# Scores of the second cross attention as 128 + 128 + 36 contraction rows, maxima in pairs, shift copied by ScalarE

## The edit

In the second cross attention alone, the 296 contraction rows of the three products (three times 96, and 8 of shift) are laid out anew. The first matmul of a half contracts 128 rows: the 96 of high by high and 32 of high by low; the second 128 rows: 64 of low by high and 64 of high by low; the third 36: the last 32 of low by high and the 4 shift rows of that half. The third matmuls of the two halves lie in rows 0 to 35 and 64 to 99 (tiles ctxC and QC) and are issued one behind the other, after the others of both halves. Copies by DMA bring the rows of context and queries to their places; the low queries are first written to a staging tile, QlS. Maxima are made for two slices of keys at a time, in both spare banks, and read by one reduce; the maxima go to TensorE in a tile with zeros between, by 8 small matmuls, and ScalarE copies the result, negated, to QC. The semaphores of the experts' loads are merged: expert 0 waits for its own, 1 and 2 for the loads up to 2, 3 to 5 for those up to 5, 6 to 8 for all. Pairs of semaphores in the first layer's self attention and feed-forward network are merged too (kv into ks, fu into fg; not shown).

```diff
@@ -50,6 +50,7 @@
 FF = 384
 FC = FF // P
 WBLK = 32
+SHR = 32
 EXPERTS, CAP, HID = 8, 160, 512
 HC = HID // P
 
...
@@ -187,6 +188,11 @@
         rinv = sb("rinv", [P, BLOCKS])
         m16 = sb("m16", [P, BLOCKS], F16)
 
+        mz = sb("mz", [P, 4 * BLOCKS], F16)
+        ctxC = sb("ctxC", [P, 2 * KPAD], F16)
+        QlS = pool32[:, 4608:8704].bitcast(F16)
+        QC = pool32[:, 9216:11264].bitcast(F16)
+
         tq = Qh[:, :].bitcast(F32)
         tl = Ql[:, :].bitcast(F32)
         tp = Ph[:, :].bitcast(F32)
...
@@ -259,6 +266,7 @@
                 self.tail = self.n < NCH
                 self.early = 2 if self.tail else 1
                 self.parts = 1 if self.tail else 2
+                self.paired = name == "x1"
                 self.krows = KM if mask == "keys" else KS
                 self.mrows = KM if mask == "keys" else CD
                 self.events = [[] for _ in range(B * self.n)]
...
             def room(self, g, steps):
 
                 if self.tail:
                     return 1
+                if self.paired:
+                    return 1 if g % self.n in (0, self.n - 4) and g else 2
                 if g % self.n == self.n - 4 or g and g % self.n == 0:
                     return 1
                 return 3 if steps == self.n else 4
...
@@ -318,9 +347,18 @@
             what, b, k = e
             o = t.bank(e)
             free, count = t.free(e)
-            if count > 1:
+            if t.paired:
+                for other in t.earlier[e]:
+                    pe.wait_ge(*t.free(other))
+            elif count > 1:
                 pe.wait_ge(free, count - 1)
-            if what == "max":
+            if what == "max" and t.paired:
+                j = k // 2
+                for s in range(2):
+                    k0, n = t.slices[k % 2 * 2 + s]
+                    ins = nc.tensor.matmul(MISC[s][:, 0:n], Qh[0:CD, b * ROWS + j * P:b * ROWS + (j + 1) * P],
+                                           ctxTh[0:CD, b * KPAD + k0:b * KPAD + k0 + n], start=True, stop=True)
+            elif what == "max":
                 j, s = divmod(k, t.ns)
                 k0, n = t.slices[s]
                 ins = nc.tensor.matmul(o[:, 0:n], Qh[0:t.mrows, b * ROWS + j * P:b * ROWS + (j + 1) * P],
@@ -331,7 +369,12 @@
                                            start=False, stop=True)
             elif what == "shift":
                 pe.wait_ge(sem("max_ready"), t.layer * B + b + 1)
-                ins = nc.tensor.transpose(o.bitcast(F16)[SHIFT:SHIFT + NSH, 0:P], m16[:, :], ident16)
+                for j in range(BLOCKS if t.paired else 0):
+                    r = slice(SHR + DH * (j // 4), SHR + DH * (j // 4) + 4)
+                    ins = nc.tensor.matmul(o[r, j % 4 * P:(j % 4 + 1) * P], mz[:, 4 * j:4 * j + 4], ident16,
+                                           start=True, stop=True)
+                if not t.paired:
+                    ins = nc.tensor.transpose(o.bitcast(F16)[SHIFT:SHIFT + NSH, 0:P], m16[:, :], ident16)
             elif what == "head":
                 ins = pe_head_T(pe, b, k, o)
             else:
...
@@ -340,6 +383,29 @@
                     at = (PACKS // 2 * k + c) * P
                     ins = nc.tensor.transpose(o[:, c * P:(c + 1) * P], flatO[:, at:at + P], ident)
             ins.then_inc(t.written(e)[0], 1)
+
+        def pe_packed(pe, g, half, parts):
+
+            t = att1
+            b, i = divmod(g, t.n)
+            k0, n = chunk(t.chunks[i])
+            o = PS[0:n, g % 2 * ROWS + half * HALF:g % 2 * ROWS + (half + 1) * HALF]
+            q = slice(b * ROWS + half * HALF, b * ROWS + (half + 1) * HALF)
+            at = slice(b * KPAD + k0, b * KPAD + k0 + n)
+            for part in parts:
+                if part == 2:
+                    r = slice(DH * half, DH * half + SHR + 4)
+                    ins = nc.tensor.matmul(o, ctxC[r, b % 2 * KPAD + k0:b % 2 * KPAD + k0 + n],
+                                           QC[r, b * HALF:(b + 1) * HALF], start=False, stop=True)
+                else:
+                    ins = nc.tensor.matmul(o, (ctxTh, ctxTl)[part][:, at], (Qh, Ql)[part][:, q],
+                                           start=(part == 0), stop=False)
+            return ins
+
+        def pe_packed_all(pe, g):
+            pe_packed(pe, g, 1, (0, 1))
+            pe_packed(pe, g, 0, (2,))
+            pe_packed(pe, g, 1, (2,)).then_inc(sem("x1_scores"), 1)
 
...
@@ -380,22 +446,30 @@
                 if i == t.n - 2:
                     pe.wait_ge(*t.free(("shift", b + 1, 0)))
                 pe.wait_ge(t.sem("exp"), g + 1)
-                pe_scores(pe, t, ahead, 0)
+                if t.paired and i == t.n - 2:
+                    pe.wait_ge(sem(f"cl{(b + 1) % 2}"), 32 * ((b + 1) // 2 + 1))
+                    pe.wait_ge(sem("moved1"), 16 * 5)
+                if t.paired:
+                    pe_packed(pe, ahead, 0, (0, 1))
+                else:
+                    pe_scores(pe, t, ahead, 0)
             for e in events[0:1]:
                 pe_misc(pe, t, e)
-            if ahead < B * t.n:
+            if ahead < B * t.n and t.paired:
+                pe_packed_all(pe, ahead)
+            elif ahead < B * t.n:
                 pe_scores(pe, t, ahead, 1).then_inc(t.sem("scores"), 1)
-            for e in events[1:2]:
+            for e in events[1:1 if t.paired else 2]:
                 pe_misc(pe, t, e)
             pe.wait_ge(t.sem("p_high"), g + 1)
             pe.wait_ge(t.sem("p_low"), g + 1)
             if i == 0 and b:
                 pe.wait_ge(t.sem("normed"), b)
             pe_out(pe, t, g, range(0, 4))
-            for e in events[2:3]:
+            for e in events[1 if t.paired else 2:2 if t.paired else 3]:
                 pe_misc(pe, t, e)
             pe_out(pe, t, g, range(4, BLOCKS)).then_inc(t.sem("out"), 1)
-            for e in events[3:]:
+            for e in events[2 if t.paired else 3:]:
                 pe_misc(pe, t, e)
 
...
@@ -456,9 +530,17 @@
             if t is not att0:
                 pe_busy(bank(0), 5)
             pe.wait_ge(*t.free(("shift", 0, 0)))
+            if t is att1:
+                pe.wait_ge(sem("ctx_b"), 16 * 4)
+                pe.wait_ge(sem("cl0"), 32)
+                pe.wait_ge(sem("moved0"), 16 * 5)
             for g in range(2):
-                pe_scores(pe, t, g, 0)
-                pe_scores(pe, t, g, 1).then_inc(t.sem("scores"), 1)
+                if t is att1:
+                    pe_packed(pe, g, 0, (0, 1))
+                    pe_packed_all(pe, g)
+                else:
+                    pe_scores(pe, t, g, 0)
+                    pe_scores(pe, t, g, 1).then_inc(t.sem("scores"), 1)
             if t is not att1:
                 pe.wait_ge(sem("ctx_nl"), B)
             for g in range(B * t.n):
...
@@ -503,7 +585,12 @@
             what, b, k = e
             act.wait_ge(*t.written(e))
             o = t.bank(e)
-            if what == "head":
+            if what == "shift":
+                for half in range(2):
+                    r = slice(SHR + DH * half, SHR + DH * half + 4)
+                    ins = nc.scalar.activation(QC[r, b * HALF:(b + 1) * HALF], o[r, :], ACT.Copy, scale=-1.0)
+                ins.then_inc(t.free(e)[0], 1)
+            elif what == "head":
                 act_head_T(act, b, k, o).then_inc(t.free(e)[0], 1)
             else:
                 if t is not att1 and b >= B - 2:
...
@@ -549,7 +638,12 @@
             what, b, k = e
             dve.wait_ge(*t.written(e))
             o = t.bank(e)
-            if what == "max":
+            if what == "max" and t.paired:
+                src = PS[:, 6 * HALF:8 * HALF].rearrange("p (s k) -> p s k", s=2)[:, :, 0:t.slices[0][1]]
+                nc.vector.tensor_reduce(mx[:, b % 2, 2 * k:2 * k + 2], src, X, ALU.max).then_inc(t.free(e)[0], 1)
+                if k == t.units // 2 - 1:
+                    dve_round(dve, t, b)
+            elif what == "max":
                 nc.vector.tensor_reduce(mx[:, b % 2, k:k + 1], o[:, 0:t.slices[k % t.ns][1]], X, ALU.max)\
                     .then_inc(t.free(e)[0], 1)
                 if k == t.units - 1:
...
@@ -576,7 +670,11 @@
                 src = m8[:, :]
             if nb:
                 dve.wait_ge(*t.written(("shift", nb - 1, 0)))
-            nc.vector.tensor_scalar(m16[:, :], src, NEG, -NEG, ALU.max, ALU.min).then_inc(sem("max_ready"), 1)
+            dst = m16[:, :]
+            if t.paired:
+                dst = mz.rearrange("p (h x) -> p h x", h=2)[:, :, 0:16:5]
+                src = src.rearrange("p (h x) -> p h x", h=2)
+            nc.vector.tensor_scalar(dst, src, NEG, -NEG, ALU.max, ALU.min).then_inc(sem("max_ready"), 1)
 
         def dve_norm(dve, t, b):
 
...
@@ -599,19 +697,20 @@
             if t is not att1:
                 dve.wait_ge(sem("cf"), 16)
             dve_round(dve, t, 0)
-            dve_misc(dve, t, ("shift", 0, 0))
+            if not t.paired:
+                dve_misc(dve, t, ("shift", 0, 0))
```

(111 more changed lines are left out.)

## What the kernel has to compute

```python
def _L1_xattn_ref(x, context, Wq, Wk, Wv, Wo, bo):
    HEADS, DIM_HEAD = 16, 64
    b, n, _ = x.shape
    h, d = (HEADS, DIM_HEAD)
    scale = d ** (-0.5)
    q = (x @ Wq).reshape(b, n, h, d).transpose(0, 2, 1, 3)
    k = (context @ Wk).reshape(b, -1, h, d).transpose(0, 2, 1, 3)
    v = (context @ Wv).reshape(b, -1, h, d).transpose(0, 2, 1, 3)
    sim = jnp.einsum('bhid,bhjd->bhij', q, k) * scale
    attn = jax.nn.softmax(sim, axis=-1)
    out = jnp.einsum('bhij,bhjd->bhid', attn, v)
    out = out.transpose(0, 2, 1, 3).reshape(b, n, h * d)
    return out @ Wo + bo

x = x + _L1_xattn_ref(_layernorm(x, axis=-1), ctx_768, ...)   # then self attention, then 8 experts + overflow
```

## The kernel as it stood

| | us |
|---|---|
| median of 3 runs | 677.67 (676.43 to 679.26) |
| profiled execution, own time | 675.4 |
| its span | 673.6 |
| TensorE busy in the span | 616.6 (92%) |
| VectorE busy | 519.6 (77%) |
| ScalarE busy | 410.2 (61%) |
| GpSimd busy | 68.8 (10%) |

### Its profile

One profiled execution on the slowest core, in us unless ns is written; L12 is line 12 of the kernel. 1 busy time (PEld: TensorE's weight loads), 2 busy tenths in 40 slices (PEclk: granted clock), 3 DMA queues, 4 the chain that ended last, 5 costly groups with the idle time before them and its releaser, 6 DMA issues.

```text
span 673.6 us, 13777 instructions
## 1 busy us (share of the span) xinstructions
PE 616.6 (92%) x5701; PEld 381.4 (57%) x5701; DVE 519.6 (77%) x844; ACT 410.2 (61%) x515; POOL 68.8 (10%) x80
## 2 busy tenths in 40 slices
PE   7989999999698689998999999999999999888997
PEld 4535566666475343555666666666666666544443
DVE  6777888862557849799898989889898955166997
ACT  2637777884212635666777777777777788612553
POOL 5577000000100000000000000000000000830000
PEclk9988999999899889999999999999999999999999
DMA  9552000001400000000000000000000000800000
GB/s 183 122 146 65 1 2 1 2 1 54 112 1 0 1 0 1 1 1 2 1 2 1 2 1 2 1 2 1 2 1 2 1 2 20 264 1 0 1 1 16
DMA packets 26041, 17.23 MB, mean 26 GB/s; under 512 B 14188, under 2 KB 23852, under 8 KB 25964
## 3 DMA queue, kind: packets, MB, share of 16 engines
q1 hardware_dynamic: 25686, 16.14, 9.6%
q10 hardware_dynamic: 287, 0.15, 0.1%
HBM read 16.01 MB, written 0.26 MB: 24 GB/s over the span
## 4 chain that ended last, share of the span: by engine, by line
PE 62%; DVE 21%; issue 5%; ACT 4%; POOL 3%; DMA 3%; SPq 1%; POOLq 0%; DVEq 0%; ACTq 0%
PE PS L351 7%; PE PS L352 7%; PE PS L353 7%; PE PS L326 6%; DVE Pl L545 6%; PE PS L366 5%; PE PS L370 5%; PE PS L368 5%; PE PS L937 4%; DVE mx L553 3%; POOL ctxNl L782 2%; DVE pool L589 2%; DVE mx L434 1%; DVE Qh L558 1%; PE PS L1688 1%
## 5 line engine op out<-in xcount | busy, mean ns | idle before, releaser
L545 DVE TENSOR_TENSOR Pl<-pool,Ph 128x1024 f16<-128x1024 f32 (+1 forms) x136 | 166.8, 1227 | 31.5 <-ACT Ph L499 30.9
L553 DVE TENSOR_REDUCE mx<-PS 128x1 f32<-128x401 f32 (+1 forms) x272 | 152.6, 580 | 36.8 <-PE PS L326 35.1
L490 ACT ACTIVATE pool<-PS 128x1024 f32<-128x1024 f32 (+1 forms) x136 | 139.1, 1023 | 59.7 <-PE PS L353 57.2
L499 ACT ACTIVATE Ph<-pool 128x1024 f16<-128x1024 f32 (+1 forms) x136 | 143.7, 1057 | 45.0 <-PE PS L370 43.3
L366 PE MATMUL PS<-ctxNh,Ph 128*128 128x97 f16 (+1 forms) x1088 | 158.2, 206 | 11.7 <-DVE pool L589 7.5
L370 PE MATMUL PS<-ctxNh,Pl 128*128 128x97 f16 (+1 forms) x1088 | 158.0, 207 | 0.0
L368 PE MATMUL PS<-ctxNl,Ph 128*128 128x96 f16 (+1 forms) x1088 | 157.6, 205 | 0.0
L366 PEld LDWEIGHTS PS<-ctxNh,Ph 128*128 128x128 f16 (+1 forms) x1088 | 105.9, 97 | 34.0 <-issue 11.5
L368 PEld LDWEIGHTS PS<-ctxNl,Ph 128*128 128x128 f16 (+1 forms) x1088 | 105.7, 97 | 13.5
L370 PEld LDWEIGHTS PS<-ctxNh,Pl 128*128 128x128 f16 (+1 forms) x1088 | 105.6, 97 | 0.0
L351 PE MATMUL PS<-Qh,ctxTh 104*128 104x512 f16 (+3 forms) x272 | 104.3, 383 | 0.1
(11 more groups left out here) (259 smaller groups left out, 782.9 us busy)
## 6 DMA issues: line engine op xcount, KB each, us to landing
pool<-in_ctx_dram SPq DMA_DIRECT2D x8, 432.0 KB, 3.7
ctxTh<-in_L_ffn_w_dram SPq DMA_DIRECT2D x12, 256.0 KB, 5.6
pool<-in_ctx_dram SPq DMA_DIRECT2D x8, 144.0 KB
pool<-in_L_xattn_Wq_dram SPq DMA_DIRECT2D x2, 512.0 KB, 4.9
pool<-in_L_xattn_Wo_dram SPq DMA_DIRECT2D x2, 512.0 KB, 9.2
ctxTl<-in_L_ffn_w_dram SPq DMA_DIRECT2D x4, 256.0 KB, 5.9
pool<-in_L_xattn_Wkv_dram SPq DMA_DIRECT2D x2, 384.0 KB, 8.2
ch<-in_ch_dram SPq DMA_DIRECT2D x1, 536.0 KB
```

What stands on the lines that cost most here:

```text
L490: nc.scalar.activation(P32[0:n, at], PS[0:n, at], ACT.Exp).then_inc(t.sem("exp"), 1)
L499: nc.scalar.activation(Ph[0:n, at], P32[0:n, at], ACT.Copy).then_inc(t.sem("p_high"), 1)
L545: nc.vector.tensor_tensor(Pl[0:n, at], P32[0:n, at], Ph[0:n, at], ALU.subtract).then_inc(t.sem("p_low"), 1)
L553: nc.vector.tensor_reduce(mx[:, b % 2, k:k + 1], o[:, 0:t.slices[k % t.ns][1]], X, ALU.max)\
```

## Forecast, written ahead of the run

The prediction took the second cross attention to be bound by TensorE. Its terms, -23 + 3 + 4 + 2 + 2.5 = -11.5 us, gave 666 us; it predicted 665.5 us, range 658 to 674.

## On the chip

New time over old: 1.0406, so slower.

The changed kernel took 704.08 us (median; 700.42 to 708.99) against 677.05 (674.33 to 679.26) for the kernel before: ratio 1.0406, 95% interval 1.0331 to 1.0481. It is slower by 27 us where 12 us less were forecast. The profiled execution, the slowest of the four, took 708.99 us with a span of 707.2.

A forecast was written before the change was run, and what follows sets the result against it.

The forecast's parts named there:

- -23 us of matmuls: Second cross attention's scores: two of six full matmuls become one overlapping pair, saving 0.22 us in each of 104 chunk steps.
- +11.5 us of costs: Added items: 3 us small shift matmuls, 4 maxima in pairs, 2 before first scores, 2.5 after the attention.
- a pair of 36-row matmuls costs one matmul: Score matmuls, each chunk step: two 36-row matmuls in different row halves and banks run side by side, costing 0.22 us.
- maxima in pairs, 4 us: Attention steps with maxima: pairs take both banks, so TensorE waits for VectorE more often; 4 us added.
- its matmuls (3 us): Shift of the scores: eight small matmuls instead of one transpose, an estimated 0.4 us x 8 = 3 us added.
- The start: Before the first scores: five copies of query rows must land, partly replacing VectorE's 1.23 us shift copy; 2 us added.
- The tail: After the attention: ScalarE waits for expert 5 before converting expert 3, so conversion 4 ends about 2.5 us later.
- The slow side of the forecast: Score matmuls: the two 36-row matmuls do not overlap, nothing is saved, added items stay, 684 us; slower given 0.06.

## Review

### Why the prediction was wrong

**The main cause of the 27 us is the maxima in pairs: put alone into the kernel before, they took it from 674.8 to 688.8 us, 14 us; nothing stands against them, because the gain from the packed scores did not come.** The forecast was -23 us of matmuls and +11.5 us of costs. In the last sequence, where the scores stand alone, thirteen steps went from 30.49 to 30.36 us: about 0.01 us a step, 1 us in all. The costs came to about 28 us.

**Step that failed first: "a pair of 36-row matmuls costs one matmul", 0.22 us, which made the -23 us.** That two matmuls in different row halves overlap was right: with the two 36-row matmuls apart from each other, full ones between them, each cost 0.41 us, 0.82 a step, and the kernel took 726.2 us; side by side they cost 0.41 together. But the price of a pair inside full matmuls is 0.41 us and not 0.22, next to 0.43 for the two full matmuls that it replaced. In the changed kernel's trace a full matmul's weights are loaded as soon as the one before has started; those of the 36-row pair only at 580.93, 0.30 us after the last full matmul's start, and those of the full one behind the pair only at 581.26, 0.32 us after the pair's start. Full matmuls follow each other after 0.22 us, so 0.19 us go there and back. The Trainium skill, "TensorEngine Tiling (Array Packing)", section Key Properties, says that changing the tiling mode drains TensorE. The trace agrees, and puts the price there and back at 0.19 us. The overlap had been read from 24 float32 matmuls of 64 rows in 1.61 us, one long burst of the same row size: the row shows the rate within the burst and nothing of its edges. The change crosses the edge twice in each of 104 steps.

**Step that failed second: "maxima in pairs, 4 us".** Alone they cost 14 us. One reduce of 802 elements takes 0.99 us, less than two of 0.57, and in the kernel with pairs alone VectorE's busy time did fall, from 519.6 to 510.0 us. But a pair holds both spare banks: TensorE can't write the next before VectorE has read this one, and both work in order, so in a step with two pairs they take turns. The timeline of VectorE in the changed kernel:

```profile
445.66 0.99 DVE L643 TENSOR_REDUCE mx<-PS 128x2 f32<-128x802 f32 x1 [0.65 <-PE PS L359]
446.57 1.21 DVE L634 TENSOR_TENSOR Pl<-pool,Ph 65x1024 f16<-65x1024 f32 x1
447.70 0.98 DVE L643 TENSOR_REDUCE mx<-PS 128x2 f32<-128x802 f32 x1
449.30 0.99 DVE L643 TENSOR_REDUCE mx<-PS 128x2 f32<-128x802 f32 x1 [0.61 <-PE PS L359]
```

From 445.66 to 449.30 are 3.64 us for one step with four slices of keys, where one with three single maxima had taken 2.86 before; VectorE idles 0.61 us in it while TensorE writes. A step with one pair takes 2.67 us, as one with two single maxima did, so two steps with six slices grow from 5.7 to 6.3 us. In the attention VectorE's idle time before the maxima, released by TensorE, rose from 22.7 us to 47.2 with pairs alone and to 67.4 in the changed kernel.

**A cost that was not seen: ScalarE's copy of the shift.** The forecast priced only its matmuls (3 us). In the changed kernel the next pair of maxima needs the bank in which the shift lies, and ScalarE comes to it after its exponentials and in two copies of 1.19 us together. For VectorE's single copy of 1.23 us TensorE had waited 0.5 us at that place. Timeline after:

```profile
435.84 0.40 PE L374 MATMUL PS<-ch,mz 128*4 128x128 f16 x8
437.14 1.02 ACT L572 ACTIVATE pool<-PS 128x1024 f32<-128x1024 f32 x1 [0.51 <-PE PS L398]
438.19 1.19 ACT L591 ACTIVATE pool<-PS 4x512 f16<-4x512 f32 x2
439.52 0.83 PE L359 MATMUL PS<-ctxTh,Qh 96*128 96x401 f16 x2 [1.80 <-ACT pool L591]
```

TensorE stands for 1.80 us, 10.8 us in six sequences. In five of the six its granted clock then fell to half, the 1.2 GHz level after 2.4, for about 3.4 us; the attention had no such stretch before. In the fifth sequence, where TensorE waited just as long, it stayed at full (the last two lines are granted clock in the windows, third number from the end):

```profile
482.01 0.50 PE L359 MATMUL PS<-ctxTh,Qh 96*128 96x401 f16 x2 [1.80 <-ACT pool L591]
492.53 0.20 DVE L682 RECIPROCAL rinv<-PS 128x8 f32<-128x8 f32 x1
439.50:443.00 3.50, 3.48 (x20) 2.10 (x20) 2.24 (x3) 1.06 (x1) 0.00 (x0) 0.51 0.00 0
478.00:486.00 8.00, 6.06 (x73) 3.41 (x72) 4.11 (x5) 5.33 (x6) 0.00 (x0) 1.00 0.00 0
```

That sequence (451.34 to 492.53) took 41.2 us, the four others between reciprocals 42.4 to 42.7, and with VectorE copying the shift, maxima still in pairs, they took 40.1. So a fall of the clock costs about 1.4 us, five of them 7 us of this execution, and the wait itself about 1.1 us a sequence. With VectorE copying the shift and the pairs kept, the kernel took 693.4 us, ratio 1.026, and its profile had the full clock there. The time of the changed kernel's four executions goes with their mean clock: 709.0 us at 0.965, 704.3 at 0.970, 703.9 at 0.971, 700.4 at 0.979. Why the clock fell after five of six equal waits stays open.

**How the parts add up**, by ratio to the kernel before:

| scores | maxima | shift copied by | ratio | sequence, us |
|---|---|---|---|---|
| packed | one at a time | VectorE | 1.010 | 38.5 |
| packed | one at a time | ScalarE | 1.019 | 39.2 |
| packed | in pairs | VectorE | 1.026 | 40.1 |
| packed | in pairs | ScalarE (the change) | 1.041 | 42.5 |
| as before | in pairs | VectorE | 1.019 | 40.3 |
| as before | one at a time | VectorE (the kernel before) | 1 | 38.3 |

Of the 4.1%, 1.0% is the packing with its copies, the eight small matmuls and the merged waits, 0.9% ScalarE's shift, 1.6% the pairs, and 0.6% comes only where both meet. That last part is no larger than the widths of the intervals; the falls of the clock, which in the attention only this kernel's profile has, are of its size.

**Steps that were right, or nearly.** The start: the first scores came 2.7 us later, 1.1 of which the profile already had before the attention, so 1.6 for the forecast's 2. The tail: it was forecast at 2.5 us for the merged waits on the experts' loads, and ScalarE's conversions for experts 3 and 4 did wait for the load of expert 5:

```profile
611.65 2.00 ACT L913 ACTIVATE ctxNh<-ctxTh 128x1024 f16<-128x1024 f32 x2 [2.70 <-DMA ctxTh<-in_L_ffn_w_dram]
```

The second half of the output matmuls then waited 3.57 us instead of 1.17, 2.4 more. The first line here is the kernel before, the second the changed one, the third the one with packed scores and ScalarE's copy but single maxima:

```profile
583.47 2.92 PE L406 MATMUL PS<-pool,Bp 128*128 128x128 f32 x24 [1.17 <-ACT pool L512]
614.56 5.46 PE L480 MATMUL PS<-pool,Bp 128*128 128x128 f32 x24 [3.57 <-ACT pool L599]
592.67 2.92 PE L481 MATMUL PS<-pool,Bp 128*128 128x128 f32 x24 [3.50 <-ACT pool L600]
```

In the changed kernel the 24 matmuls ran at 0.50 granted clock, 5.46 us instead of 2.92, and the tail, from the last reciprocal to the residual add, grew from 14.0 to 18.9 us in the profiled execution. The third kernel had the same wait at the full clock, and there it grew by 2.3 us, as forecast. The 3 us for the eight small matmuls no run takes alone; with single maxima and VectorE's copy, the packed scores and these matmuls together made the attention 2.8 us longer. With pairs alone and each expert's own wait, after a wait of 1.84 us, the clock fell there too (4.14 us). So this fall is not the merged waits' alone, and what sets it off stays open.

The slow side of the forecast, a pair worth nothing with all added items kept, was priced at 684 us; its own terms give 677.7 + 11.5 = 689. The measured 704 lies above both because the costs, too, were taken too small.

### What to carry to other kernels

Small matmuls in different row halves share the array, but a lone pair between full-row matmuls pays for going over on both sides: 0.19 us here, nearly the 0.22 that the overlap saved. Count the edges, and look for a gain in long runs of such matmuls (no run here tried it). Merging two buffers into one larger operation saves fixed cost on the reader and takes the double buffer away from the writer: if both engines work in order, ask what the writer does while the reader is at it. A small copy moved to a less busy engine lands behind that engine's long operations; what counts is when the bank comes free.

### What the runs showed of the hardware

A 36-row matmul of 512 columns between full ones costs TensorE 0.41 us, alone or as two side by side; a full one costs 0.22. Weights of a full-row matmul were loaded while another full-row matmul was running (load and matmul both at 580.41), those of the 36-row one only 0.30 us after that matmul's start. Waits of TensorE of 1.8 us were followed by a stretch at half the granted clock in five of six cases, and one of 3.57 us too, but another of 3.50 us was not: the length of the wait alone did not decide it.
